# Four streams of two tiles on two PSUM banks each, in place of two streams of four tiles on four, with the engines' turns written out

**Trace summary.** How to read it: one execution, slowest core, us unless ns; L and a number is a source line. 1 busy time by engine, 2 the same in 40 slices (tenths; PEclk the granted TensorE clock), 3 DMA queues, 4 the chain that set the end, 5 groups by cost and what they waited for, 6 DMA issues and landing times.

```text
span 492.1 us, 11381 instructions; the slowest of 8 cores (486.2 to 492.1 us)
## 1 busy us (share of the span) xinstructions
PE 440.9 (90%) x4677; PEld 272.2 (55%) x4677; DVE 325.6 (66%) x812; ACT 222.1 (45%) x406; POOL 168.6 (34%) x233
## 2 busy tenths in 40 slices
PE   8899977899899989999969998699978987998787
PEld 3466643576456655666625663366753634677435
DVE  7877486784664475765567957788665378885652
ACT  4765323564322104554335623566742435676320
POOL 5582102811000010001011004989721168885230
PEclk9999999999999999999988999999998999999988
DMA  5849100001000000000000000000000000000001
GB/s 128 184 96 264 37 25 8 1 11 27 9 2 0 0 1 1 1 3 11 25 10 1 1 2 1 0 3 1 4 2 1 0 1 0 3 3 3 1 1 43
DMA packets 12055, 11.28 MB, mean 23 GB/s; under 512 B 6066, under 2 KB 9060, under 8 KB 12004
## 3 DMA queue, kind: packets, MB, share of 16 engines
q1 hardware_dynamic: 12004, 10.56, 8.6%
HBM read 8.45 MB, written 0.52 MB: 18 GB/s over the span
## 4 chain that ended last, share of the span: by engine, by line
PE 54%; DVE 30%; ACT 9%; issue 3%; POOL 2%; DMA 1%; SPq 1%; DVEq 0%; POOLq 0%
PE bank_o L748 5%; PE bank_s L720 5%; PE bank_s L735 5%; DVE keys L1654 3%; DVE floored L1659 3%; DVE keys L1647 3%; DVE row_max L826 3%; PE bank_o L1124 3%; ACT probs L1557 3%; DVE probs L828 3%; PE bank_s L1111 2%; PE bank_s L1721 2%; PE bank_o L1733 2%; PE bank_s L312 2%; PE bank_s L1105 2%
## 5 line engine op out<-in xcount | busy, mean ns | idle before, releaser
L410 POOL TENSOR_TENSOR root<-var,minus_half 128x4 f32<-128x4 f32 x16 | 16.2, 1018 | 193.3 <-DVE var L385 193.3
L826 DVE TENSOR_REDUCE row_max<-bank_s 128x16 f32<-128x1024 f32 x32 | 39.2, 1224 | 25.1 <-PE bank_s L720 24.9
L796 ACT ACTIVATE probs_t<-bank_s 128x512 f32<-128x512 f32 x64 | 34.9, 595 | 31.3 <-PE bank_s L735 31.2
L1612 POOL TENSOR_TENSOR keys<-keys 128x1024 f32<-128x1024 f32 x16 | 37.8, 2366 | 18.3 <-DVE keys L1654 18.3
L735 PEld LDWEIGHTS bank_s<-ident,probs 128*128 128x128 f32 x256 | 28.4, 143 | 25.9 <-ACT probs L805 22.7
L805 ACT ACTIVATE probs<-probs 128x1024 f32<-128x1024 f32 x32 | 33.8, 1056 | 18.7 <-DVE probs L828 18.4
L828 DVE TENSOR_TENSOR probs<-bank_s,row_max 128x1024 f32<-128x1024 f32 x32 | 39.2, 1224 | 1.1
L735 PE MATMUL bank_s<-ident,probs 128*128 128x128 f32 x256 | 35.5, 283 | 2.3 <-ACT probs L805 2.2
L720 PE MATMUL bank_s<-keys,q_t 64*64 64x512 f32 x256 | 35.4, 611 | 1.3 <-ACT probs_t L796 0.7
L748 PE MATMUL bank_o<-values,probs_t 128*64 128x18 f32 x1024 | 35.6, 212 | 0.0
L748 PEld LDWEIGHTS bank_o<-values,probs_t 128*64 128x64 f32 x1024 | 32.4, 138 | 5.2 <-issue 4.7
(11 more groups left out here) (316 smaller groups left out, 1010.2 us busy)
## 6 DMA issues: line engine op xcount, KB each, us to landing
w<-in_moe SPq DMA_DIRECT2D x3, 512.0 KB, 7.8
w_qkv<-in_wqkv SPq DMA_DIRECT2D x2, 768.0 KB, 6.8
keys<-k_t SPq DMA_DIRECT2D x64, 16.0 KB
w_up<-in_up SPq DMA_DIRECT2D x2, 341.0 KB, 7.3
x<-in_x_in SPq DMA_DIRECT2D x2, 256.0 KB, 3.8
ctx<-in_ctx_t SPq DMA_DIRECT2D x2, 256.0 KB, 4.5
mask<-in_mask_l SPq DMA_DIRECT2D x8, 64.0 KB, 6.9
w_lo<-in_lo SPq DMA_DIRECT2D x2, 256.0 KB, 7.2
```

The lines of the kernel that those rows point to most:

```text
L796: act.activation(st.probs_t[:, c * PAIRS // 2:(c + 1) * PAIRS // 2, :], turned_4[:, c, :, :], ACT.Copy).then_inc(pt_ready.sem, 1)
L826: dve.tensor_reduce(st.row_max[:, :], scores_3, AX, ALU.max).then_inc(max_ready.sem, 1)
L1612: pool.tensor_tensor(a, a, crossed_qk, ALU.add).then_inc(rotated.sem, 1)
```

**Starting point.**

| what | us |
|---|---|
| median of 3 timed runs | 493.16 |
| span of the profiled execution, slowest core | 492.1 |
| spans of the 8 cores | 486.2 to 492.1 |
| TensorE busy (matmul) | 440.9 (90%) |
| VectorE busy | 325.6 (66%) |
| ScalarE busy | 222.1 (45%) |
| GpSimd busy | 168.6 (34%) |
| weighing of the values, 32 tiles (L748) | 35.6 |
| turning of the probabilities, 32 tiles (L735) | 35.5 |
| ScalarE copy of 128x512 out of PSUM (L796), one | 0.595 |
| granted TensorE clock, mean over the cores | 0.978 to 0.996 |

**Computes.**

```python
x = x + _L0_xattn_ref(_layernorm(x), ctx, ctx, w_q, w_k, w_v, w_o)
x = x + _L0_ffn_ref(_layernorm(x), ...)     # W x plus one of four low-rank experts, routed by cosine
x = x + _L1_xattn_ref(_layernorm(x), ctx, ctx, ...)   # causal mask
x = x + _L1_ffn_ref(_layernorm(x), gate_w, w1, w3, w2)
x = x + _L2_xattn_ref(_layernorm(x), ctx, ctx, mask_Bx1xSxS2_ff0, wo_w, wo_b)  # no q, k, v weights; relu
x = x + _L2_ffn_ref(_layernorm(x), W_r, W_k, W_v, mu_r, mu_k)
x = x + _L3_xattn_ref(_layernorm(x), ctx, ctx, mask_SxS2_bk1, ...)
x = x + _L3_ffn_ref(_layernorm(x), ...)

# a cross attention (L1's)
scores = jnp.einsum('bhsd,bhtd->bhst', qh, kh) * scale
scores = jnp.where(mask, -jnp.inf, scores)
probs = jax.nn.softmax(scores, axis=-1)
out = jnp.einsum('bhst,bhtd->bhsd', probs, vh)
return out @ Wo.T + bo

# L1_ffn: 16 experts of 64 columns, the best 4 weighted by renormalised softmax
g = jnp.einsum('th,ehi->tei', x, w1)
u = jnp.einsum('th,ehi->tei', x, w3)
expert_out = jnp.einsum('tei,eih->teh', jax.nn.silu(g) * u, w2)
out = jnp.einsum('teh,te->th', expert_out, scores)

# L2_ffn: xr, xk mix a token with the one before it
out = sigmoid(xr @ W_r.T) * (jnp.square(jax.nn.relu(xk @ W_k.T)) @ W_v.T)

# L3_ffn: two layers of local attention (8 heads of 64, rotary, causal in a window) and a gelu-gated MLP (341 wide)
q = l2norm(q) * qs; k = l2norm(k) * ksc
q, k = rotary_xpos(q, k)
x = x + local_attention(q, k, v) @ wo
h = a * jax.nn.gelu(g, approximate=False)
x = x + h @ w2 + b2
```

**Modification.** Streams become four with two tiles each. The stream's products become 256 columns wide, and both products of a pair (gate and up) share one bank. A stream has two banks, `a` and `b`, that all its stages reuse, so that a tile of an attention is finished before the next one's scores begin. Buffers are overlaid (`room`, `desk`, `chunk`) to fit. Each engine signals through one counting semaphore per stream. The order of the engines' operations is no longer stepped by rule but read from a string per engine, where a digit names the stream that takes its next step (4 is the shared preparation). All idle products but ten at the start are gone. The sigmoid of L2 becomes a tanh, whose table also has the exponential; the routing of the experts runs once for each stream. Keys of the first attention are spread by engines for two streams and by DMA for the other two.

```diff
-STREAMS = 2
+STREAMS = 4
 GT = TILES // STREAMS
...
-def take_turns(part, eng, streams):
-    def whole(i, stages):
-        yield from pause(LAG if i == 1 else 0)
-        for stage in stages:
-            yield from steps_of(stage, part, eng)
...
+def take_turns(part, eng, all_stages):
+
+    turns = [program_of(stages, part, eng) for stages in all_stages]
+    over = object()
+    for i in TURNS[part]:
+        next(turns[int(i)], over)
...
+TURNS = {
+    "sync": (
+        "442444444443012301234401230123"
+    ),
+    "tensor": (
+        "0000112203131420304012032011212012102020110012100110021111223220303223223003010133011013201320331313"
...
-                self.bank_s = ctx.enter_context(nc.psum_tensor(f"bank_s_{i}", [P, 2, 512], F32))
-                self.bank_o = ctx.enter_context(nc.psum_tensor(f"bank_o_{i}", [P, 512], F32))
-                self.bank_j = ctx.enter_context(nc.psum_tensor(f"bank_j_{i}", [P, 512], F32))
+                self.banks = ctx.enter_context(nc.psum_tensor(f"banks_{i}", [P, 2, 512], F32))
+                self.a, self.b = self.banks[:, 0, :], self.banks[:, 1, :]
...
-        def use_table(act, name):
-
-            if tables.get("now") != name:
-                act.preload_act_table_set(name)
-            tables["now"] = name
+        def use_table(act, *names):
+
+            if tables.get("now") not in names:
+                act.preload_act_table_set(names[0])
+                tables["now"] = names[0]
```

In the cross attention, on TensorE (its matching parts on the other engines are in the same order of steps):

```diff
                 def scores(u):
-                    if u == 0:
+                    if u:
+                        pe.wait_ge(added.sem, added.at(u))
+                    else:
...
-                    if u == GT - 1 and st.i == 1:
-                        pe.wait_ge(added.sem, added.at(u - 1))
-                        keep_clock(pe, st.bank_j[:, :], 4)
...
-                for k in range(-1, GT + 1):
-                    if 0 <= k < GT:
-                        turn_probs(k)
-                    if 0 < k:
-                        turn_o(k - 1)
-                    yield from pause(SCORES_AT)
-                    if k + 1 < GT:
-                        scores(k + 1)
-                    yield from pause(WEIGH_AT - SCORES_AT)
-                    if 0 <= k < GT:
-                        weigh_values(k)
-                    if 0 < k:
-                        project_o(k - 1)
-                    yield from pause(ROUND - WEIGH_AT)
+                for u in range(GT):
+                    scores(u)
+                    yield
+                    turn_probs(u)
+                    yield
+                    weigh_values(u)
+                    yield
+                    turn_o(u)
+                    yield
+                    project_o(u)
+                    yield
```

The mixture's pairs of products, and the last product of the channel mix on ScalarE:

```diff
+                def pair(c):
+                    if c >= 2:
+                        pe.wait_ge(weighted.sem, weighted.at(c - 1))
+                    pe.matmul(bank(c)[:, 0:GTOK], two_experts(w_1, c), st.x_t[:, :], start=True, stop=True)
+                    pe.matmul(bank(c)[:, GTOK:2 * GTOK], two_experts(w_3, c), st.x_t[:, :], start=True, stop=True)\
+                      .then_inc(pair_in_psum.sem, 1)
...
-                use_table(act, TABLE_SIGMOID)
+                use_table(act, TABLE_TANH)
                 act.wait_ge(r_in_psum.sem, r_in_psum.at(1))
-                act.activation(gate[:, :], bank_r, ACT.Sigmoid).then_inc(sig.sem, 1)
+                act.activation(gate, st.b[:, 0:GTOK], ACT.Tanh, scale=0.5).then_inc(tanh_done.sem, 1)
```

More of the change, by code:

```diff
@@ L76, in steps_of @@
[L76 to L99, removed]
@@ L102, with __init__ @@
[L102 to L111, removed]
-def take_turns(part, eng, streams):
-    def whole(i, stages):
-        yield from pause(LAG if i == 1 else 0)
-        for stage in stages:
-            yield from steps_of(stage, part, eng)
[L121 to L126, removed]
+    def __init__(self, **engines):
+        self.engines = engines
@@ L184, in build_program @@
         ln_gb = [sb(f"ln_gb{l}", [P, 2]) for l in range(DEPTH)]
[L186 to L192, removed]
+        goes_on = sb("goes_on", [P, GT * EXPERTS])
         class Stream:
@@ L206, in __init__ @@
[L206 to L209, removed]
+                self.x_t = own("x_t", [P, GTOK])
+                self.shifted_t = own("shifted_t", [P, GTOK])
+                self.probs = own("probs", [P, HEADS, S])
+                self.probs_t = own("probs_t", [P, PAIRS, P])
@@ new lines, in __init__, with in_room @@
+                self.room = own("room", [P, 8 * INNER])
+                at = [0]
+                def in_room(floats, dt=F32):
+                    part = self.room[:, at[0]:at[0] + floats]
+                    at[0] += floats
+                    assert at[0] <= 8 * INNER
+                    return part.bitcast(dt) if dt != F32 else part
+                self.keys = in_room(KH * GTOK).rearrange("p (h t) -> p h t", h=KH)
+                self.ctx = in_room(GTOK)
+                self.k_t = in_room(GTOK)
@@ new lines, in __init__ @@
+                self.values = in_room(GSEQ * PAIRS * 2 * VC).rearrange("p (b r j d) -> p b r j d", b=GSEQ, r=PAIRS, j=2)
+                self.mask = in_room(GT * 2 * S)
+                self.mask_in = self.mask.rearrange("p (u b k) -> p u b k", u=GT, b=2)
+                self.mask_16_flat = [in_room(GT * S, BF16) for _ in range(3)]
+                self.mask_16 = [t.rearrange("p (u b k) -> p u b k", u=GT, b=2) for t in self.mask_16_flat]
+                self.desk = own("desk", [P, 3 * INNER])
@@ L264, in counted, with signals @@
-        def counted(st, name):
-            return Signal(st.sems[name], st.counts[name])
+        def signals(st, engine, names):
+            base = st.signalled[engine]
+            made = {}
+            for k, n in enumerate(names):
+                made.setdefault(n, []).append(base + k + 1)
+            st.signalled[engine] += len(names)
+            found = {n: Signal(st.done[engine], base, places) for n, places in made.items()}
+            st.last.update({n: Signal(st.done[engine], places[-1], []) for n, places in made.items()})
+            return tuple(found.values()) if len(found) > 1 else next(iter(found.values()))
@@ L291, in build_program @@
                                 (ln_gb[l][:, :], w["ln"][l])]
[L292 to L295, removed]
+        loaded = {n: semaphore("loaded_" + n) for n in ("L0_k", "L0", *loads)}
+        loads["L0"] = [(attn_w["L0_" + n][:, :], w["L0_" + n]) for n in "qvo"]
+        loads["L0_k"] = [(attn_w["L0_k"][:, :], w["L0_k"])]
+        x_loaded, ctx_loaded, mask_loaded, blanked, k_placed = (
+            [semaphore(f"{n}_{i}") for i in range(STREAMS)]
+            for n in ("x_loaded", "ctx_loaded", "mask_loaded", "blanked", "k_placed"))
+        k_batches = [0] * STREAMS
+        edges = [semaphore(f"edges_{i}") for i in range(STREAMS)]
+        stored = semaphore("stored")
         ident_drawn = semaphore("ident_drawn")
@@ new lines, in split_mask, with value_products, copy_values @@
+            yield
+        def value_products(pe, st, bank, weights):
+            by_parity = weights.rearrange("p (r j d) -> p r j d", j=2, d=HD)
+            for b in range(GSEQ):
+                for j in range(2):
+                    last = pe.matmul(bank[j * S:(j + 1) * S, b * S:(b + 1) * S], st.ctx[:, b * S:(b + 1) * S],
+                                     by_parity[:, :, j, :], start=True, stop=True)
+            return last
+        def copy_values(act, st, bank, v_ready):
+            act.wait_ge(blanked[st.i], 3)
+            for j in range(2):
+                rows = slice(j * S, (j + 1) * S)
+                src = bank[rows, 0:GTOK].rearrange("p (b r d) -> p b r d", b=GSEQ, d=HD)
+                act.activation(st.values[rows, :, :, j, 0:HD], src, ACT.Copy).then_inc(v_ready.sem, 1)
@@ L456, in prepare_keys, with place_keys, count_keys @@
+        def place_keys(sp, st, src):
+            for h in range(HEADS):
+                rows = slice(h * HD, (h + 1) * HD)
+                sp.dma_start(st.keys[rows, h % KH, :], src[rows, :]).then_inc(k_placed[st.i], 16)
+        def count_keys(st):
+            k_batches[st.i] += 1
+            return 16 * HEADS * k_batches[st.i]
         def prepare_keys(st, name, project=True):
@@ new lines, in open_stream @@
+            stats, gathered, eps_added, newton, normed = on_vector[:5]
+            root_ready = signals(st, "gpsimd", ["root_ready"])
+            bank_v = st.a if st is streams[-1] else st.b
+            values_at = (1, 3)[bank_v is st.b]
+            order = ["kt_ready", "xt_ready", "qt_ready"]
+            on_scalar = signals(st, "scalar", order[:values_at] + ["v_ready"] * 2 + order[values_at:]
+                                + ["spread_on_act"] * (len(on_act) * by_engines))
+            kt_ready, v_ready, xt_ready, qt_ready = [on_scalar[order_at] for order_at in (
+                (0, 1, 2, 3) if bank_v is st.a else (0, 3, 1, 2))]
@@ new lines, in open_stream @@
```

(163 more changed lines are left out.)

1534 lines of the change are left out of this document (689 added, 845 removed).

**Outcome.** The kernel now needs 1.7% more time.

The changed kernel takes 501.88 us (median of 4 runs, 499.87 to 503.16) against 493.11 us: a ratio of 1.0173, 95% interval 1.0143 to 1.0203. It is slower by 1.7%; 456 us were forecast.

What follows compares the result with a forecast made beforehand. TensorE was taken to bound the kernel. Real products of 379.6 + 5 us, 12 of start, 12 of end and 45 of gaps gave about 454 us, or 456 us on the timed runs' scale, range 432 to 484.

Steps and rivals of the forecast that it cites:

- the real products at their old price: TensorE's products without the idle ones: 379.6 us, from 440.9 us busy less 61.3 us of idle products.
- halved shapes: Smaller operations in four streams: 5 us more on TensorE, 20 to 30 us more on VectorE and ScalarE each.
- The gaps: TensorE's idle time: 12 us at the start, 12 at the end, 45 left by fixed order and VectorE-bound stretches.
- the 112 us: Part of the 492.1 us span before, beyond 379.6 us of real products, said to do nothing for the result.
- The smaller engines: VectorE and ScalarE: 20 to 30 us more work each from halved shapes and repeated chains, both with room.
- table loads: ScalarE reloading tables for streams in different stages: 20 more at 1283 ns cost 26 us, partly exposed.
- The way to a slower kernel: Waits, table loads, ill-fitting order and clock drops keep TensorE's real work at 77% of span: 500 us; slower by over 2%: 0.09.
- The rival: Same as the way to a slower kernel: without filler the clock drops in gaps; 385 / 0.77 gives 500 us; chance 0.09.

**Why the prediction was wrong.**

The forecast was 456 us, faster; the kernel took 501.9 us, 1.7% slower than before. The main cause of the slower time is that the change leaves out the idle products. Left out alone, with nothing else changed, they made the kernel before take 518.4 instead of 493.1 us (ratio 1.0538, 1.0471 to 1.0605), at a granted clock of 0.871 in place of 0.978. Where neither kernel has them to speak of, all the rest of the change, the four streams and the written order, is worth 16.5 us (518.4 to 501.9). Putting 40.5 us of idle products back into the changed kernel, with its start edited, brought it to 495.4 us, still 0.5% above the kernel before. So the missing idle products account for most of the loss of 1.7%, but giving them back does not bring the 456 us.

**The step that failed: the real products at their old price.** The sum took 379.6 us of real products, the busy time of before less 61.3 us of idle ones, added 5 us for halved shapes, and left out the 61.3 us as time that does nothing for the result. They had been buying the clock at which the 379.6 us were measured. In the changed kernel the real products took 425.1 us on the slowest core, 40.5 us over the forecast 384.6. Term by term this is most of the miss of 46 us. With 40.5 us of idle products put back in two stretches and the start edited the same products took 388.3 us at a clock of 0.948: the term of 384.6 us fits only a clock near that. The cores of one execution fit this: 490.2 us at a clock of 0.927, 500.9 us at 0.888, with the same program, though such a pair alone does not tell cause from effect. The Trainium skill, TensorE: Matmul & The Clock Gate, "HAM oscillation — how this bites in real kernels", describes an engine that falls back to its slow clock at waits and starts each next piece of work cold; the trace agrees, with 2.8 us of waiting at 57 us and a clock of 0.50 from 60 to 80 us.

**The gaps: the size came out, but only at the low clock.** 12 us of start, 12 of end and 45 between, 69 us, were forecast; TensorE was idle for 72.0 us. The old order without idle products left 86.9 us. This is what the interleaving is worth on TensorE's idle time, about 15 us, or 11 with the ten idle products that the changed kernel keeps (75.8 us), and not the 43 us that stand between 112 and 69: the 112 us counted the idle products as gaps. The sum needed the full clock and the small gaps at once, and no kernel had both. In the one with 40.5 us of idle products put back, at a clock of 0.948, idle time and idle products together were 106.7 us (66.2 and 40.5), little under the 112.5 us of the kernel before (51.2 and 61.3).

**The smaller engines: VectorE under-sized, ScalarE not.** 20 to 30 us more each were forecast for VectorE and ScalarE, and 26 us of table loads on ScalarE besides. VectorE had 41.7 us more (325.6 to 367.3). ScalarE had 41.4 us more (222.1 to 263.5): 24.4 in table loads (19 more at 1283 ns; 20 were forecast) and 17.0 in the rest. ScalarE's share of the chain that ended last fell from 9% to 5%. VectorE is busy for 43 of 50 us where the local attention begins (300 to 350 us), and from 313 to 342 us the chain that ended last runs through it without a break; what that costs was not tried apart.

**The way to a slower kernel: the clock named rightly, the number right by luck.** The rival named a falling clock without filler, and had real work at 77% of the span, 385 / 0.77 = 500 us. The kernel took 501.9 us, but not by that sum, which has the real products at their old 385 us: they took 425.1 us, 85% of the span. Slower by over 2% had a chance of 0.09, as did within 2%, where the result of 1.7% lies. The rows of before could not show what the clock does without filler, since filler stood at the long waits; that was a reason to widen the range upwards, not to take the full clock as given.

**The start: a side cause.** Moving GpSimd's late tables behind the streams' first roots took away the stall in which the clock fell and won nothing (504.3 us). Issuing the fourth stream's keys ahead of the loads besides gave 499.1 us, 0.8% under the changed kernel. Taking the first attention's copies out of the sync queue altogether, by giving ScalarE the work, gave 504.7 us. So the number of copies in the sync queue does not by itself set the pace.

**What stays open.** Idle products put back in the first third alone lifted the mean clock from 0.914 to 0.939 and left the time at 500.6 us. With three edited starts the same products took 504.3 to 500.35, 499.1 to 498.3 and 504.7 to 500.45 us, never slower and never with intervals apart. With another 32 in the local attention they were worth 9.4 us (504.7 to 495.4). In the old order 61.3 us of them saved 25 us. That they pay less now because the idle time lies in many short gaps, so that a product placed in the order often stands before real work, fits these results but was not isolated. No kernel with a full set of idle products in the new order was run. Nor was one in which the written order keeps VectorE's tiny operations out of GpSimd's way (the first point of the last section), which on the slowest core is 5.2 us of the chain that ended last.

**What to carry to other kernels.**

Before idle products are counted as time to be won, run the kernel without them: that one number was 25 us here, against a forecast gain of 37 us. Busy time read at one granted clock is a price at that clock; where a change removes the filler, price the products at the lower clock too, and ask where filler will stand in the new order. A better interleaving is worth the fall in TensorE's idle time measured at equal filler (86.9 to 75.8 us here, with the ten idle products that were kept counted in).

**What the runs showed of the hardware.**

**A tiny VectorE operation can take as long as a large one of GpSimd.** L361 multiplies 128x2 by 128x2. It took 160 ns at least and 161 ns in the median, and once as much as 2352; the same operation before (128x4) never took over 165. From the changed kernel's timeline:

```profile
302.72 2.35 POOL L1559 TENSOR_TENSOR room<-room 128x1024 f32<-128x1024 f32 x1 [0.50 <-DVE room L1608]
302.74 2.34 DVE L361 TENSOR_TENSOR step<-step,var 128x2 f32<-128x2 f32 x1
```

It began 0.02 us after GpSimd's addition and ended with it. The Trainium skill, SBUF — State Buffer, "Who interferes with whom", has a VectorE instruction with two SBUF inputs contend with a GpSimd instruction that reads SBUF, and the second to issue wait; the trace agrees, with these 2.34 us. The written order brings such pairs together: L361 took 5.7 us in three calls between 296 and 352 us.

```profile
L361 DVE TENSOR_TENSOR step<-step,var 128x2 f32<-128x2 f32 x3 | 5.7, 1887 | 0.1
```

All three stand in the chain that ended last, where they take 5.7 us in place of 0.5 (start, us):

```profile
302.74 2.35 DVE step L361
...
320.97 2.36 DVE step L361
...
340.74 0.98 DVE step L361
```

**The low clock outlasts the wait.** After its wait of 2.8 us at 57 us TensorE was busy for 17.7 of the 20 us from 60 us on and still had 0.50; a stretch can look full because it is slow. Busy share alone does not tell the two apart, the clock beside it does.

**Key copies cost by number.** A copy of 8 KB holds the sync queue for 0.62 us, and so did one of 16 KB before; 224 of the first replace 96 of the second. The queue's part of the chain that ended last went from 1% to 9%. That alone does not set the pace: with 32 copies fewer and their work on ScalarE the kernel took 504.7 us.
